# Cluster logits moved to TensorE, first loads issued by use, new instruction orders, and 40 places with three identity matmuls

### What is the reference?

```python
x = x + attn_a(layernorm(x))      # cluster attention, 8 x 512 x 256, 16 heads
x = x + ffn(layernorm(x))         # 8 experts, the best one per row
x = x + attn_b(layernorm(x))      # landmark attention, 16 heads, 64 landmarks
x = x + ffn(layernorm(x))

def attn_a(x):                    # the part that the change touches
    q, k, v = split(x @ w_attn.T + b_attn)
    logits = einsum('bctd,cd->bct', x.reshape(B, 64, 8, C), w_assign)
    w = softmax(logits, axis=-1)                     # over the 8 rows of a cluster
    ck, cv = weighted sums of k and v by w, per cluster
    # each group of 64 queries sees earlier clusters and its own 64 keys
    y = softmax([q @ ck.T, q @ k.T]) @ [cv, v]
    return y @ w_proj.T + b_proj
```

### Which lines change?

The logits come from eight matmuls per batch on the transposed rows (`lc`); VectorE adds a table that is zero on a cluster's own eight rows and very negative elsewhere, and takes the negated maximum; ScalarE computes the exponentials with their sum and brings out the selection matrix; the division by the sum goes into ScalarE's copy of the weighted rows (`xb`). The first rows come in two loads, constants get semaphores by use, and ten of the small loads go out from ScalarE's queue. `pT` has four buffers for two. All orders of all engines are new, and 40 items `idle` are added to TensorE's lists (16 in the cluster attention, 24 in the landmark attention): each claims a bank, multiplies the identity by itself into it three times, and frees it.

```diff
-            sp.dma_start(X[:, 0:NT, :], xv[0]).then_inc(s_x[0], 16)
-            for dst, src in loads:
-                sp.dma_start(dst, src).then_inc(s_const, 16)
+            for i in range(2):
+                sp.dma_start(X[:, 2 * i:2 * i + 2, :], xv[0][:, 2 * i:2 * i + 2]).then_inc(s_x0[i], 16)
+            sp.dma_start(wqkT[:], cw[:, 0:2 * C].rearrange("(k p) n -> p k n", p=P)).then_inc(s_wqk, 16)
+            sp.dma_start(wvT[:], cw[:, 2 * C:3 * C].rearrange("(k p) n -> p k n", p=P)).then_inc(s_vw, 16)
...
+            act.dma_start(wassign[:], w["a_w_assignT"].rearrange("(k p) n -> p k n", p=P)).then_inc(s_wa, 16)
+            act.dma_start(ownc[:], w["ownc"]).then_inc(s_wa, 16)
...
 # VectorE
-                elif item == "lg":
...
-                        V_.tensor_tensor_reduce(
-                            out=dump[:], in0=xn[:, t, :], in1=wassign[:, t, :], scale=1.0, scalar=0.0,
-                            op0=ALU.mult, op1=ALU.add, accum_out=logit[:, t:t + 1]).then_inc(s_logit, 1)
+                elif item == "lc":
...
+                    pre.emptied(V_.tensor_tensor(out=clog[:], in0=gb[:, 0:P], in1=ownc[:], op=ALU.add), n, item)
+                    pre.brought_out(dve, n, [item])
+                    V_.tensor_reduce(out=cmax[:], in_=clog[:], axis=AX.X, op=ALU.max, negate=True).then_inc(s_cmax, 1)
                 elif item == "lsum":
-                    V_.tensor_reduce(out=lsum[:], in_=ex, axis=AX.X, op=ALU.add).then_inc(s_lsum, 1)
-                    dve.wait_ge(s_lsum, n * 3 + 2)
-                    V_.reciprocal(lmax[:], lsum[:]).then_inc(s_lsum, 1)
-                    V_.tensor_tensor(out=lrow[:].rearrange("t (c j) -> t c j", j=8), in0=ex,
...
+                    V_.reciprocal(cinv[:], csum[:]).then_inc(s_cinv, 1)
 # ScalarE
+                    nc.scalar.activation(clog[:], clog[:], ACT.Exp, bias=cmax[:], accum_out=csum[:]).then_inc(s_lexp, 1)
+                elif item == "wT":
+                    gb = pre.filled_bank(act, n, item)
+                    pre.emptied(nc.scalar.activation(wsel[:].rearrange("p t c -> p (t c)"), gb[:, 0:P], ACT.Copy),
+                                n, item)
...
-                    wait_later(act, s_pv, n * UNITS + (u - 1))
+                    wait_later(act, s_pv, n * UNITS + (u - TURNED + 1))
 # TensorE
+                if item.startswith("idle"):
+                    pre.filled(mm(gb[:, 0:P], ident[:], ident[:], start=True, stop=True), n, item)
+                    mm(gb[:, 0:P], ident[:], ident[:], start=True, stop=True)
+                    pre.emptied(mm(gb[:, 0:P], ident[:], ident[:], start=True, stop=True), n, item)
+                    return
...
+                elif item == "lc":
+                    for kc in range(2):
+                        for t in range(NT):
+                            last = mm(gb[32 * t:32 * t + 32, 0:P], wassign[:, kc, 32 * t:32 * t + 32],
+                                      xT[:, kc, t * P:(t + 1) * P], start=(kc == 0), stop=(kc == 1))
...
 # TensorE's orders: the first line of each attention, and the cluster attention around the first router
-        0.xT0 0.xT1 0.lgT 0.q0 0.k0 0.k1 0.wT 0.q1 0.xb 0.v0 0.xbT 0.ckv 0.v1 0.score0 0.turn0 0.turn1 0.turn2
+        0.xT0 0.xT1 0.idle0 0.lc 0.q0 0.k0 0.k1 0.wT 0.q1 0.xb 0.v0 0.xbT 0.ckv 0.v1 0.score0 0.turn0 0.idle1
...
+        4.turn2 4.turn3 5.k0 5.k1 m0.rx0.0 m0.rx0.1 m0.lg0 4.score4 m0.lt0 4.weigh0 m0.rx1.0 m0.rx1.1 4.weigh1
+        4.weigh2 m0.lg1 5.wT 5.q1 m0.lt1 m0.rx2.0 m0.rx2.1 2.idle0 m0.lg2 4.weigh3 2.idle1 m0.lt2 m0.rx3.0 m0.rx3.1
+        3.idle0 m0.lg3 m0.lt3 4.turn4 4.turn5 4.turn6 4.score8 4.weigh4 3.idle1 4.turn7 m0.s2 4.yT0 5.xb 5.v0 5.xbT
...
-        m1.rx0.0 m1.rx0.1 m1.lg0 0.xT0 0.xT1 0.q0 0.k0 m1.rx1.0 m1.rx1.1 m1.lg1 m1.lt0 0.q1 0.k1 0.v0 0.v1 m1.rx2.0
+        0.idle0 0.idle1 0.idle2 m1.rx0.0 m1.rx0.1 m1.lg0 0.xT0 0.xT1 m1.rx1.0 0.q0 0.k0 0.q1 0.k1 0.v0 0.v1 0.S20
```

More of the change, by code:

```diff
@@ L616, in cluster_attention @@
         xT = sb("xT", [P, 2, T])
[L617 to L622, removed]
+        clog = sb("clog", [P, P])
+        cmax = sb("cmax", [P, 1])
+        csum = sb("csum", [P, 1])
+        cinv = sb("cinv", [P, 1])
         wsel = sb("wsel", [P, NT, 32])
@@ L632, in cluster_attention @@
         pr = sb("pr", [P, AHEAD, HQ, KEYS])
-        pT = sb("pT", [P, 2, HQ, P])
+        TURNED = 4
+        pT = sb("pT", [P, TURNED, HQ, P])
         rsum = sb("rsum", [P, 2, H])
@@ L641, in cluster_attention @@
         plan = read(CLUSTER_ORDER)
-        s_x = [sem(f"x_loaded{b}") for b in range(B)]
+        s_x = [None] + [sem(f"x_loaded{b}") for b in range(1, B)]
         s_ident = sem("identity")
-        s_const = sem("const_loaded")
+        s_x0 = [sem("first_rows_loaded"), sem("second_rows_loaded")]
+        s_wqk, s_wa = sem("qk_weights_loaded"), sem("assign_loaded")
+        s_rot, s_vw, s_late = sem("qk_tables_loaded"), sem("v_weights_loaded"), sem("last_tables_loaded")
         s_zero = sem("zeroed")
@@ L650, in cluster_attention @@
         s_xn = sem("xn_ready")
[L651 to L654, removed]
+        s_cmax = sem("cluster_max")
+        s_lexp = sem("cluster_exp")
+        s_cinv = sem("cluster_scale")
         s_keys = sem("keys_placed")
@@ L716, in body @@
                 elif item == "xn":
+                    if n == 0:
+                        pool.wait_ge(s_late, LATE)
                     pool.wait_ge(s_xn, (n + 1) * NT)
@@ L751, in body @@
                         for m in range(a, b):
-                            dve.wait_ge(s_x[m], 16)
+                            if m > 0:
+                                dve.wait_ge(s_x[m], 16)
                             for t in range(m * NT, (m + 1) * NT):
+                                if m == 0 and t % 2 == 0:
+                                    dve.wait_ge(s_x0[t // 2], 16)
                                 V_.bn_stats(stats[:, t, :], X[:, t, :]).then_inc(s_stats, 1)
@@ L805, in body @@
                     hh = int(item[1])
+                    if n == 0:
+                        dve.wait_ge(s_rot, ROT)
                     gb = pre.filled_bank(dve, n, item)
@@ L811, in body @@
                 elif item == "ckv":
+                    if n == 0:
+                        dve.wait_ge(s_rot, ROT)
+                        dve.wait_ge(s_vw, VW)
                     gb = pre.filled_bank(dve, n, item)
@@ L823, in body @@
                     i = int(item[1])
+                    if n == 0:
+                        dve.wait_ge(s_vw, VW)
+                        dve.wait_ge(s_zero, 1)
                     gb = pre.filled_bank(dve, n, item)
@@ L872, in _ @@
         def _(act):
+            act.dma_start(wassign[:], w["a_w_assignT"].rearrange("(k p) n -> p k n", p=P)).then_inc(s_wa, 16)
+            act.dma_start(ownc[:], w["ownc"]).then_inc(s_wa, 16)
+            for dst, src in ((bqk, "a_bqk"), (tabq, "tabq"), (tabk, "tabk"), (parity, "parity")):
+                act.dma_start(dst[:], w[src]).then_inc(s_rot, 16)
+            act.dma_start(bv[:], w["a_b_attn"][2 * C:3 * C].partition_broadcast(P)).then_inc(s_vw, 16)
+            act.dma_start(tabc[:], w["tabc"]).then_inc(s_vw, 16)
+            act.dma_start(mask[:], w["maska"]).then_inc(s_late, 16)
+            act.dma_start(bp[:], w["a_b_proj"].partition_broadcast(P)).then_inc(s_late, 16)
             def body(item, n, par):
@@ L877, in body @@
                     hh = int(item[1])
+                    if n == 0:
+                        act.wait_ge(s_rot, ROT)
                     pre.brought_out(act, n, [item])
@@ L902, in body @@
                 elif item == "vcl":
+                    if n == 0:
+                        act.wait_ge(s_zero, 1)
                     pre.brought_out(act, n, ["ckv"])
@@ L947, in body @@
                         last = nc.tensor.transpose(gb[:, t * P:(t + 1) * P], xn[:, t, kc * P:(kc + 1) * P], ident[:])
-                elif item == "lgT":
-                    pe.wait_ge(s_logit, (n + 1) * NT)
-                    last = nc.tensor.transpose(gb[0:NT, 0:P], logit[:], ident[:])
+                elif item == "lc":
+                    if n == 0:
+                        pe.wait_ge(s_wa, WA)
+                    pre.brought_out(pe, n, ["xT0", "xT1"], item)
+                    for kc in range(2):
+                        for t in range(NT):
+                            last = mm(gb[32 * t:32 * t + 32, 0:P], wassign[:, kc, 32 * t:32 * t + 32],
+                                      xT[:, kc, t * P:(t + 1) * P], start=(kc == 0), stop=(kc == 1))
                 elif item in ("q0", "q1", "k0", "k1"):
@@ L960, in body @@
                 elif item == "wT":
-                    pe.wait_ge(s_lw, n + 1)
-                    pe.nop(nofuse=True)
-                    last = nc.tensor.transpose(gb[:, 0:NT], lrow[:], ident[0:NT, 0:NT])
+                    pe.wait_ge(s_lexp, n + 1)
+                    last = nc.tensor.transpose(gb[:, 0:P], clog[:], ident[:])
                 elif item == "xb":
@@ L975, in body @@
```

(100 more changed lines are left out.)

543 lines of the change are left out of this document (217 added, 326 removed).

### What did one profiled run look like?

One profiled execution on the slowest core, in us unless ns is written; L12 is line 12 of the kernel. 1 busy time (PEld: TensorE's weight loads), 2 busy tenths in 40 slices (PEclk: granted clock), 3 DMA queues, 4 the chain that ended last, 5 costly groups with the idle time before them and its releaser, 6 DMA issues. The chain is left out here.

```text
span 1215.3 us, 37321 instructions
## 1 busy us (share of the span) xinstructions
PE 1004.8 (83%) x15173; PEld 719.9 (59%) x15173; DVE 806.8 (66%) x2036; ACT 622.6 (51%) x1371; POOL 481.9 (40%) x491
## 2 busy tenths in 40 slices
PE   4789888777899876887899988587899988776988
PEld 2566565554767654556666676355576766545653
DVE  4898889754868895677655565855654666564636
ACT  1455554542656544656565565245465575253640
POOL 2234434234434660067431346701642346415612
PEclk9899889877999997999999999888899999887998
DMA  9600000002212010001010101100131100103423
GB/s 321 219 3 3 2 3 2 2 19 79 86 40 63 29 33 16 2 34 65 11 54 29 57 12 45 48 1 20 45 98 45 46 15 19 45 18 104 127 81 105
DMA packets 51320, 62.08 MB, mean 51 GB/s; under 512 B 5712, under 2 KB 46416, under 8 KB 51152
## 3 DMA queue, kind: packets, MB, share of 16 engines
q1 hardware_dynamic: 45392, 43.94, 11.2%
q0 software_dynamic: 5760, 15.74, 4.0%
HBM read 30.04 MB, written 29.62 MB: 49 GB/s over the span
## 5 line engine op out<-in xcount | busy, mean ns | idle before, releaser
L727 POOL TENSOR_TENSOR a_pr<-a_pr,a_smax 128x512 f32<-128x512 f32 x128 | 133.4, 1042 | 239.0 <-DVE a_smax L845 229.2
L1185 POOL TENSOR_TENSOR b_tm<-b_aw,b_sq 128x320 f32<-128x320 f32 (+1 forms) x96 | 74.2, 775 | 152.0 <-ACT b_sq L1401 142.0
L1165 POOL TENSOR_TENSOR b_pa<-b_pa,b_amax 128x512 f32<-128x512 f32 x64 | 67.7, 1059 | 107.7 <-ACT b_pa L1373 102.7
L913 ACT ACTIVATE a_pr<-a_pr 128x512 f32<-128x512 f32 x128 | 78.3, 630 | 59.1 <-POOL a_pr L727 59.1
L919 ACT ACTIVATE a_pT<-a_bank 128x512 f32<-128x512 f32 x128 | 72.4, 594 | 65.8 <-PE a_bank L1023 34.8
L274 POOL DMA_INDIRECT rows_sorted<-f_rows,f_pos x60 | 58.7, 978 | 101.4 <-DVE f_pos L365 82.5
L839 DVE TENSOR_TENSOR a_pr<-a_bank,a_mask 128x512 f32<-128x512 f32 x128 | 82.9, 683 | 20.7 <-PE a_bank L1001 14.8
L1520 PE MATMUL b_bank<-b_aw 64*64 64x80 f32 x1536 | 76.0, 240 | 19.9 <-DVE b_aw L1304 18.8
L1010 PE MATMUL a_bank<-ident,a_pr 128*128 128x128 f32 x512 | 78.2, 293 | 15.9 <-ACT a_pr L913 14.9
L1533 PE MATMUL b_bank<-b_uq,b_sq 64*64 64x80 f32 (+1 forms) x1536 | 73.1, 232 | 21.9 <-DVE b_uq L1295 20.9
L1520 PEld LDWEIGHTS b_bank<-b_aw 64*64 64x64 f32 x1536 | 62.9, 138 | 41.0 <-issue 40.2
(11 more groups left out here) (224 smaller groups left out, 2355.3 us busy)
## 6 DMA issues: line engine op xcount, KB each, us to landing
f_xg<-rows_sorted SPq DMA_DIRECT2D x42, 256.0 KB, 2.8
results_sorted<-f_yg SPq DMA_DIRECT2D x42, 256.0 KB, 2.3
rows_sorted<-f_yg SPq DMA_DIRECT2D x2, 2944.0 KB, 18.0
X<-in_x SPq DMA_DIRECT2D x8, 512.0 KB, 8.4
out<-X SPq DMA_DIRECT2D x7, 512.0 KB
experts_w<-in_e_wT SPq DMA_DIRECT2D x2, 1024.0 KB, 9.6
rows_sorted<-f_rows,f_pos POOLq DMA_INDIRECT x60
f_rows<-results_sorted,f_pos POOLq DMA_INDIRECT x60
```

The source lines that it names most:

```text
L727: nc.gpsimd.tensor_tensor(out=pr[:, u % AHEAD], in0=pr[:, u % AHEAD], in1=smax[:, u % AHEAD, :].unsqueeze(2).broadcast_to([P, HQ, KEYS]), ...
L913: nc.scalar.activation(pr[:, u % AHEAD], pr[:, u % AHEAD], ACT.Exp, scale=float(HD) ** -0.5)\
L1165: nc.gpsimd.tensor_tensor(out=p, in0=p, in1=amax[:, (n * NA + u) % AHEAD].unsqueeze(2).broadcast_to([P, H8, M]), op=ALU.subtract).then_inc ...
L1185: nc.gpsimd.tensor_tensor(out=tm[:, a:b, k], in0=aw3[:, a:b, k], in1=sq[:, a:b, k], op=ALU.subtract).then_inc(s_tm, 1)
```

### How long did it take before?

| | |
|---|---|
| median of three executions | 1220.2 us (1218.34 to 1226.73) |
| the profiled execution: time, span | 1217.06 us, 1215.3 us |
| TensorE busy | 1004.8 us, 83% of the span |
| VectorE busy | 806.8 us, 66% |
| ScalarE busy | 622.6 us, 51% |
| GpSimd busy | 481.9 us, 40% |
| mean granted TensorE clock | 0.926 of full speed |

### What happened to the run time?

The edit saved 3.0% of the run time.

The changed kernel takes 1186.41 us (median of ten, 1182.29 to 1192.58), the kernel before 1224.36 us (ten, 1218.34 to 1231.31). The ratio is 0.9697 with a 95% interval of 0.9669 to 0.9726: by it 3.0%, or 37 us, faster. So runs are compared by their ratios, and a difference in us is a difference of ratios times 1224 us.

What follows compares the result with a forecast made beforehand. The prediction took waits at the start, then VectorE in the first batches, and TensorE's clock to set the pace; gains of 6 + 16 + 16 = 38 us off 1220 gave about 1182 us, 8 times in 10 between 1140 and 1214.

Steps and rivals of the forecast that it cites:

- three mechanisms: Where the change acts: the start, VectorE in the first batches, and TensorE's clock, predicted to gain 6 + 16 + 16 us.
- the start: First projections on TensorE: following the transposes at about 12 us instead of 16.36, with some clock back; 6 us gained.
- the relief of VectorE: First batches, VectorE-bound: 4.1 us a batch less work, of which some 16 us over about four batches reach the end.
- the clock and the lists: TensorE's waits: identity products keep it busy and its clock up; 16 us net, including new orders and four `pT` buffers.
- the price of an identity place: TensorE: two 128x128 products take 0.38 us, so 40 places of three cost about 23 us, mostly where it would wait.
- The feared outcome: Identity products ahead of ready work, above all in landmark chains: about 1235 us; slower by over 1% given 0.09.

### Why was the prediction right?

The forecast was 1182 us, 38 us below before, in a range of 1140 to 1214 us; measured were 1186.41 us and 37 us (ratio 0.9697). The direction and the sum hold, and each of the three mechanisms shows in the runs: the start comes earlier, VectorE sets the pace of the first batches, and the identity products hold the clock up. The parts were sized wrongly, and that the sum comes out within 1 us is luck: the start and the relief of VectorE were to bring 6 + 16 = 22 us, and the new code in the old instruction lists brought 10 us (1212.80 us, ratio 0.9919); the clock and the lists were to bring 16 us, and the new lists with their identity products brought 27 us more (0.9919 to 0.9697). The two errors cancel.

**The start (6 us forecast).** The reasoning was that the projections follow the transposes once the constants have semaphores of their own and the logits are on TensorE, and that some of the clock comes back. In the trace they begin at 13.93 us instead of 16.36 us, twelve records of them take 5.61 us instead of 7.60 us, and the first row maximum comes 6.8 us earlier (VectorE takes sixteen of them in every batch, so they serve as marks). The prediction had most of the twelve in before at the lower clock. By their length it was five (1047 to 1193 ns each, the rest 592 to 623 ns), which is most of their time; the row of the granted clock, 1.00 for the first 20 us, does not show it. In after only the first is longer, 889 ns. So the 6 us came at their place. That they reach the end was not shown, and one run speaks against it: with the new code in the old lists and VectorE's work given back, a lead of 4.0 us at that mark had shrunk to 0.2 us at the last maximum of batch 1, and that kernel took 1227.07 us, as much as before (ratio 1.0014, 0.9988 to 1.0039). VectorE was busy for 174 of the 204 us of its first four batches, so the head start most likely turned into waiting for VectorE.

**VectorE (16 us forecast).** The reasoning was that VectorE bounds the first four batches, so that 4.1 us a batch reach the end there and not later. That VectorE sets the pace is shown: work of 27.2 us given back to it in the changed kernel costs 22 us (1207.95 us, ratio 0.9880 against 0.9697), and in the first four batches the trace grows by 16 us for 13 us of VectorE's time. In the old lists the same work costs 12 us (ratios 1.0014 and 0.9919). (The work given back stands just ahead of VectorE's part of the logits, and the work taken off stood right behind the normalisation.) The forecast lies between the two. Whether the worth really depends on the lists is less sure: the 10 us between the two have an uncertainty of some 7 us, and in the traces the work delays the last row maximum of the cluster attention by 13 us in the old and in the new lists alike.

**Clock and lists (16 us forecast).** This term was mis-sized. New lists and identity products together bring 27 us beyond the rest of the code (0.9919 to 0.9697). The identity products alone are worth about 9 us of it (1196.49 us without all 40, ratio 0.9767), with some 5 us of uncertainty. So 19 us come with the lists without any identity product; the prediction had the new orders inside this term, but gave a reason for the clock only. It also put the price of an identity place too low: three products were reckoned at 0.57 us, from a row in which two transposes leave one record each, and an identity product leaves two. In the timeline of after one place lasts 0.84 us from its first start to its last end (226.81 to 227.65 us). Where the next product was ready, it began 0.77 us after the start of the place (228.65 to 229.42 us), which makes an estimated 31 us for 40 places instead of 23:

```profile
226.81 0.39 PE L949 MATMUL a_bank<-ident 128*128 128x128 f32 x2
227.03 0.39 PE L950 MATMUL a_bank<-ident 128*128 128x128 f32 x2
227.26 0.39 PE L951 MATMUL a_bank<-ident 128*128 128x128 f32 x2
227.80 0.65 PE L500 MATMUL a_bank<-f_xT,experts_router 128*32 128x128 f32 x16 [0.16 <-ACT f_xT L443]
...
228.65 0.49 PE L949 MATMUL a_bank<-ident 128*128 128x128 f32 x2
...
229.42 0.27 PE L506 MATMUL a_bank<-ident,f_ex 128*128 128x128 f32 x1
```

Behind the first of these two places the next product still had to wait 0.16 us for ScalarE, so that place cost nothing and kept TensorE busy. The granted clock of the profiled executions was 0.926 in before, 0.936 in after, and 0.917 in after without the 40 places; over the timed ones it was 0.908 to 0.922, 0.928 to 0.944 and 0.917 to 0.923. The Trainium skill, "TensorE: Matmul & The Clock Gate", Part 1 (The HAM clock gate), says that the slow clock is the default state and that activity releases it. By that rule the filled waits raise the clock, and this case agrees: with all else in place, 198 us at the lower level without the products and 153 us with them, worked out from the means of the profiled executions.

**The other side.** The feared outcome, 1235 us with identity products ahead of ready work in the landmark chains, did not come. Leaving out the 24 places of the landmark attention made the kernel slower rather than faster by the median (ratio 0.9732 against 0.9697, 4 us, inside the uncertainty).

**Main cause.** The time comes from the cluster attention, by less work on VectorE and by the new lists: the new code in the old lists brings 10 us (1212.80 us), the new lists bring another 27 us, about 9 of them through the identity products, and the old lists put back into the landmark attention alone cost 2.6 us, which is within the uncertainty. At the last row maximum of the cluster attention the trace of after leads by 28.8 us and at the end by 23.3 us.

What in the cluster lists gives the 19 us stays open. Most of it arises before the experts enter: without identity products, the new lists take 162 us and the old ones 175 us from the first row maximum to the last one of batch 3, with VectorE busy for 146 and 147 us of that, and 15.8 of the 22.6 us between the two traces at the last mark of the cluster attention are there by then. So VectorE lost idle time. In the first four batches it waits 16.9 us for scores of TensorE with the new code in the old lists and 7.1 us in the changed kernel. The granted clock of the two kernels without identity products differs there as well (0.92 in the old lists, 0.96 in the new ones), so the order and the clock that comes with it are not told apart. The four buffers of `pT` do not do it by themselves, since they were in the old lists as well; that the new lists need them was not tried on the chip.

### What carries over to other kernels?

When work is taken off the engine that sets the pace, remake the order of the other engines' work too: here the code alone brought 10 us in the old order, and the new order brought 27 us more. Test a sum of terms by putting the terms back one at a time: here two parts were off by 12 and 11 us, in opposite ways, and the sum hid it. Follow a mark that every batch leaves through both traces, and trust the lead only behind the last piece of moved work: a lead of 51.8 us at batch 5 was 28.8 us at the end of the stage. Filling TensorE's waits with identity products paid about 9 us here, for 45 us less at the lower clock.

### What did the runs show of the hardware?

Three identity products of 128x128 in a row last 0.84 us on TensorE, and the next product can start 0.77 us after the first of them; the timeline gives each of them two records, 0.39 us together, which overlap those of the next (all by the rows of 226 to 230 us, at a granted clock of 1.00). The mean granted clock and the time part company: without the 24 places of the landmark attention the clock of the profiled execution was 0.923 instead of 0.936, with the time only 4 us up by the ratio; and with the old lists there it was 0.933 at nearly the same time as the changed kernel's.
